# Group norms moved into the stages' clearing and loading blocks, and deformable layers whose first offsets come from four rows

## The chip, the cores and the metric

The kernel runs on one core of a Trainium2 chip. The metric is the device time of the whole kernel in microseconds (us); lower is better. TensorE (PE) does matrix products, VectorE (DVE) and ScalarE (ACT) elementwise work, GpSimd (POOL) clearing and some transfers, SyncE (SP) issues most of the transfers (DMAs).

## The reference

`x` is [4, 32, 64, 64] float32. Four residual stages follow one another, each on a group norm (32 groups of one channel, so one mean and one variance for each image and channel):

```python
x = x + L0(_gn(x))   # axial attention
x = x + L1(_gn(x))   # aggregation of 3x3 patches by similarity, then a two-layer product; contains a second group norm
x = x + L2(_gn(x))   # depthwise 5x5 convolutions at half and quarter size make a 5x5 kernel for each image and channel, which is applied to the norm
x = x + L3(_gn(x))   # seven deformable 3x3 convolutions

def _layer(x, ow, ob, dw, g, b):                 # one deformable layer
    offset = _conv2d(x, ow, ob)                  # 18 channels: dy and dx for 9 taps
    y = _deform_conv2d(x, offset, dw)            # bilinear samples at the moved taps, times dw
    return relu(g * batch_norm(y) + b)           # mean and variance over images and pixels
out_1 = L(1, L(0, x)); s = out_1 + L(4, x)
return L(3, L(2, s)) + L(5, s) + L(6, s)
```

## The kernel before

The 128 partitions hold 4 images x 32 channels; `x` ([128, 4096]) stays on chip. Each stage has a tag that begins its tiles' names: a (attention), b (aggregation), c (dynamic kernels), d (tiles common to the deformable layers), and e0, e4, e1, e2, e5, e6, e3 for the seven layers in the order in which they run. Engines run their own instruction lists and meet at semaphores; a `Block` is a stretch of program whose end all engines wait for.

**Between the stages.** `instance_norm` (L93) is a Block of its own: eight statistics of 512 columns on DVE (L103), a square root on ACT, then the scaled copy (L110) into the stage's padded tile. It stands behind a Block in which POOL clears whole padded tiles and SP loads constants. In stage b this Block clears `gp` (L762) and `sums`; then come the norm into `gp`, a Block that copies it to `prod` (L781), a second `instance_norm` of `prod`, and the Block with the rest, whose first steps are another scaling pass (L786) and the square `sq`. In stage c POOL clears five padded tiles and `wk` while SP issues 29 loads, four of them `wk_t` (L1088), which wait for the clearing; behind the norm POOL multiplies the taps into diagonal matrices (`spread_taps`, L1095), with which PE does the convolutions `t1`. In stage d the two pads are cleared and constants loaded, then the norm goes into the first pad.

**A deformable layer** (`window_sample`) works on the 64 rows as 16 strips of four rows, 16 tiles to a strip. Layers 0, 1, 2 and 3 are `fresh`: the first to read their source, they turn it on PE into a window table, which SP stores to DRAM (L1402); layers 4, 5 and 6 find the table there. The opening of every layer:

1. PE convolves rows in chunks of eight rows (L1465, nine taps of 128x512 each; a matmul of the program is two in the trace). ACT keeps a chunk with its bias (`keep_conv`), in two halves of four rows.
2. The offsets of the first part (`PARTS[0]`, strips 0 and 1, so chunk 0) go to a DRAM scratch: two images from SP's queue (L1369), two from POOL's. They come back transposed into `offa`, by five loads of SP (L1388) and eight of POOL; for the layers that are not fresh SP then issues the window loads (L1361). The ninth tap goes another way: DVE spreads it (`spread_last_tap`), PE turns it (`turn_last_tap`, L1481), DVE keeps it in `offb` (L1658).
3. DVE subtracts the places from the offsets (`shift`, L1683), makes the hat functions (`make_hats`) and multiplies them into weights: `wtb` for the ninth tap and four quads `wta` for the others (L1703).
4. PE turns the weights (L1496 for the ninth tap, L1501 for the rest), ACT copies them to `wsel`, PE multiplies them with the windows (L1519), and so on through 17 sweeps of two halves. The turn on L1496 of a sweep is called its b turn here. Later parts of the offsets are convolved, stored and loaded between sweeps; chunks 3 to 7 are convolved from `stack`, a copy of the rows that POOL's queue loads.

## Time and profile before

| | us |
|---|---|
| median of three runs (lowest, highest) | 4140.04 (4137.9, 4140.67) |
| profiled execution, its own time | 4133.46 |
| its span in the trace | 4131.7 |
| busy: PE, DVE, ACT, POOL | 3212.2, 2924.6, 1834.3, 301.5 |
| stage a / b / c / d begins | 0 / 726 / 1036 / 1266 |

Stage d is seven layers of 401 to 406 us. A busy share is a mean over stages whose limits differ, so the rows below are taken stage by stage. In a row of the timeline the first number is the time from the start of the span.

### The profile page before, as it was taken

To read this page: it belongs to the slowest core of one execution; us is meant where nothing else is said; L and a number is where in the kernel's file an instruction comes from. 1 tells how busy PE (TensorE), PEld (TensorE's weight loads), DVE (VectorE), ACT (ScalarE), POOL (GpSimd) and SP (SyncE) were. 2 spreads that over 40 slices of the span, in tenths; PEclk is the share of its full clock that TensorE was granted. 3 is DMA by queue.
4 is the path that set the end of the run, shared out by engine and by line. 5 is a ranking of instruction groups with operands and counts; after the bars stand their busy time and mean duration, and the time that the engine had idled before them with its cause. 6 is when DMAs were issued, how large, how long until landed. Compare 5 with 4: busy or idle time off the path is not lost. (4 is left out here: it accounts for less than half of the span.)

```text
span 4131.7 us, 87431 instructions
## 1 busy us (share of the span) xinstructions
PE 3212.2 (78%) x37273; PEld 2362.4 (57%) x37273; DVE 2924.6 (71%) x3681; ACT 1834.3 (44%) x2892; POOL 301.5 (7%) x513
## 2 busy tenths in 40 slices
PE   1478885402555999799979997999799879988997
PEld 1255553001233777477757774777477747766775
DVE  5888885667785778377747774777568657865785
ACT  1244454001001556355635663556356535654564
POOL 0000000000102200120011001100210021002100
PEclk6688887756777999899989998999899989999998
DMA  4000001035002321242123213321331133114311
GB/s 121 1 2 2 2 2 44 5 78 119 6 0 69 78 69 56 41 94 58 49 70 85 66 41 80 79 63 40 65 88 54 36 77 82 52 33 100 80 51 49
DMA packets 149391, 225.98 MB, mean 55 GB/s; under 512 B 118656, under 2 KB 123476, under 8 KB 132530
## 3 DMA queue, kind: packets, MB, share of 16 engines
q1 hardware_dynamic: 133746, 183.74, 17.6%
q0 software_dynamic: 15232, 36.29, 4.0%
q8 instruction: 313, 5.13, 0.5%
q14 instruction: 100, 0.82, 0.1%
HBM read 157.63 MB, written 24.83 MB: 44 GB/s over the span
## 5 line engine op out<-in xcount | busy, mean ns | idle before, releaser
L514 PE MATMUL a_lg_ps<-a_rmat,a_strings 96*128 96x512 f32 x256 | 160.7, 777 | 79.7 <-DVE top_x L593 46.4
L1703 DVE TENSOR_TENSOR e4s_wta<-e4s_hats 128x640 f32<-128x640 f32 x204 | 154.7, 818 | 34.6 <-PE e4s_turn_ps L1501 34.6
L1703 DVE TENSOR_TENSOR e0s_wta<-e0s_hats 128x640 f32<-128x640 f32 x204 | 154.7, 818 | 34.4 <-PE e0s_turn_ps L1501 34.4
L1703 DVE TENSOR_TENSOR e5s_wta<-e5s_hats 128x640 f32<-128x640 f32 x204 | 154.7, 819 | 34.4 <-PE e5s_turn_ps L1501 34.4
L1703 DVE TENSOR_TENSOR e2s_wta<-e2s_hats 128x640 f32<-128x640 f32 x204 | 154.7, 819 | 34.3 <-PE e2s_turn_ps L1501 34.3
L1703 DVE TENSOR_TENSOR e1s_wta<-e1s_hats 128x640 f32<-128x640 f32 x204 | 154.7, 818 | 34.4 <-PE e1s_turn_ps L1501 34.4
L1703 DVE TENSOR_TENSOR e3s_wta<-e3s_hats 128x640 f32<-128x640 f32 x204 | 154.7, 819 | 34.3 <-PE e3s_turn_ps L1501 34.3
L1703 DVE TENSOR_TENSOR e6s_wta<-e6s_hats 128x640 f32<-128x640 f32 x204 | 154.7, 819 | 34.3 <-PE e6s_turn_ps L1501 34.3
L1599 ACT COPY e1s_wsel<-e1s_turn_ps 120x1024 f32<-120x1024 f32 x136 | 135.7, 1018 | 56.9 <-PE e1s_turn_ps L1501 56.9
L1599 ACT COPY e2s_wsel<-e2s_turn_ps 120x1024 f32<-120x1024 f32 x136 | 135.7, 1018 | 56.6 <-PE e2s_turn_ps L1501 56.6
L1599 ACT COPY e0s_wsel<-e0s_turn_ps 120x1024 f32<-120x1024 f32 x136 | 135.7, 1018 | 56.2 <-PE e0s_turn_ps L1501 56.1
L1599 ACT COPY e4s_wsel<-e4s_turn_ps 120x1024 f32<-120x1024 f32 x136 | 135.6, 1018 | 55.8 <-PE e4s_turn_ps L1501 55.7
L1599 ACT COPY e6s_wsel<-e6s_turn_ps 120x1024 f32<-120x1024 f32 x136 | 135.7, 1019 | 55.7 <-PE e6s_turn_ps L1501 55.7
L1599 ACT COPY e5s_wsel<-e5s_turn_ps 120x1024 f32<-120x1024 f32 x136 | 135.6, 1019 | 55.5 <-PE e5s_turn_ps L1501 55.5
L1599 ACT COPY e3s_wsel<-e3s_turn_ps 120x1024 f32<-120x1024 f32 x136 | 135.6, 1018 | 55.1 <-PE e3s_turn_ps L1501 55.1
L469 ACT COPY a_pt<-a_turn_ps 128x512 f32<-128x512 f32 x128 | 69.1, 587 | 198.8 <-PE a_turn_ps L525 198.8
L514 PEld LDWEIGHTS a_lg_ps<-a_rmat,a_strings 96*128 96x128 f32 x256 | 56.1, 239 | 173.2 <-DVE top_x L593 80.5
L1501 PE MATMUL e2s_turn_ps<-d_ident,e2s_wta 128*120 128x128 f32 x1088 | 145.0, 283 | 3.4 <-DVE e2s_wta L1703 3.4
L1501 PE MATMUL e1s_turn_ps<-d_ident,e1s_wta 128*120 128x128 f32 x1088 | 144.9, 283 | 3.4 <-DVE e1s_wta L1703 3.4
L1501 PE MATMUL e0s_turn_ps<-d_ident,e0s_wta 128*120 128x128 f32 x1088 | 143.9, 281 | 3.2 <-DVE e0s_wta L1703 3.2
L1501 PE MATMUL e4s_turn_ps<-d_ident,e4s_wta 128*120 128x128 f32 x1088 | 144.0, 282 | 2.6 <-DVE e4s_wta L1703 2.6
L1501 PE MATMUL e5s_turn_ps<-d_ident,e5s_wta 128*120 128x128 f32 x1088 | 142.9, 280 | 3.9 <-DVE e5s_wta L1703 3.9
(662 smaller groups left out, 7953.0 us busy)
## 6 DMA issues: line engine op xcount, KB each, us to landing
b_wb<-pixel_weights_scratch SPq DMA_DIRECT2D x36, 512.0 KB
e0s_win<-windows_scratch SPq DMA_DIRECT2D x51, 320.0 KB
e4s_win<-windows_scratch SPq DMA_DIRECT2D x51, 320.0 KB
e1s_win<-windows_scratch SPq DMA_DIRECT2D x51, 320.0 KB
e2s_win<-windows_scratch SPq DMA_DIRECT2D x51, 320.0 KB
e5s_win<-windows_scratch SPq DMA_DIRECT2D x51, 320.0 KB
e6s_win<-windows_scratch SPq DMA_DIRECT2D x51, 320.0 KB
e3s_win<-windows_scratch SPq DMA_DIRECT2D x51, 320.0 KB
```

Source lines behind the costliest of these rows:

```text
L469: act.copy(pt[:, 4 * k:4 * k + 4, :], turn_ps[:, k % 2, :].rearrange("p (m n) -> p m n", n=P)).then_inc(turned_copied, 1)
L514: pe.matmul(lg_ps[:, e % 2, :], strings[0:96, e * P:(e + 1) * P], rmat[0:96, e * CH:(e + 1) * CH], start=True, stop=True).then_inc(lg_read ...
L1501: step = pe.transpose(turn_ps[0:WIN, k % 2, j, n * P:(n + 1) * P], wta[:, quad % 2, (2 * ((u - 1) % 2) + j) * B + n, :], ident[:, :])
L1599: act.copy(view(wsel[0:WIN, h % 2, 2 * (u - 1), 0, :], 0, [[COLS, 2 * B], [1, P]]), turn_ps[0:WIN, k % 2, :, :].rearrange("p a (n f) -> p ...
L1703: step = dve.tensor_tensor(view(to, a * 40, [[WIN, m], [Q, WR], [1, Q]]), view(hat, 0, [[HATS, m], [1, WR], [0, Q]]), view(hat, WR + Q * a ...
```

## The change

The stages: `centre` (DVE) and `root_of` (ACT) do the norm inside the Block that clears and loads, and `frame` clears only the borders of the padded tiles. In stage b the norm goes straight to `prod`, ACT places it in `gp`, and the second norm's scaling is folded with the weights into one pass. In stage c DVE waits for loads and clearing ahead of the first convolution.

The layers: the first part of the offsets is one strip (four rows) instead of two; the first convolution is done in two halves of 256 columns, in different banks; chunk 1 is convolved from `stack`, whose twelve loads POOL issues ahead of its stores; the loads of the first offsets go from SP's queue to ACT's; `turn_last_tap(1)` stands ahead of the first turns; DVE makes the ninth tap's hats and products first, then four tiles, then the other twelve; `shift(1)` stands behind the first strip's products, and now needs the second part's offsets.

```diff
-def instance_norm(nc, st, x, out, tag=""):
...
+def frame(pool, pad, r0, r1, c0, c1, sem):
+
+    rows, cols = pad.shape[1], pad.shape[2]
+    for part in (pad[:, 0:r0, :], pad[:, r1:rows, :], pad[:, r0:r1, 0:c0], pad[:, r0:r1, c1:cols]):
+        pool.memset(part, 0.0).then_inc(sem, 1)
+
+
+def centre(dve, link, x, out, stats, mv, rstd, ready, root, clear=None):
+
+    for c in range(NCH):
+        link(dve, dve.bn_stats(stats[:, c, :], x[:, c * CH:(c + 1) * CH]))
+    link(dve, dve.bn_aggr(mv[:, :], stats[:, :, :]))
+    dve.tensor_scalar(rstd[:, :], mv[:, 1:2], EPS, None, ALU.add).then_inc(ready, 1)
+    dve.wait_ge(root, 1)
+    link(dve, dve.reciprocal(rstd[:, :], rstd[:, :]))
+    if clear is not None:
+        dve.wait_ge(clear[0], clear[1])
+    if out is not None:
+        xin = x if len(out.shape) == 2 else x.rearrange("p (h w) -> p h w", w=W)
+        return dve.tensor_scalar(out, xin, mv[:, 0:1], rstd[:, 0:1], ALU.subtract, ALU.mult)
+
+
+def root_of(act, rstd, ready, root):
+
+    act.wait_ge(ready, 1)
+    act.activation(rstd[:, :], rstd[:, :], ACT.Sqrt).then_inc(root, 1)
...
-            pool.memset(gp[:, :, :], 0.0).then_inc(zero, 1)
-            pool.memset(sums[:, :, :], 0.0).then_inc(zero, 1)
-            pool.wait_ge(zero, 2)
...
-    instance_norm(nc, st, x[:, :], inner)
...
+            frame(pool, gp, 1, H + 1, 1, W + 1, zero)
+            frame(pool, sums, 1, H + 1, 1, W + 1, zero)
+
         @block.vector
         def _(dve):
-            link(dve, dve.tensor_copy(prod[:, 0, :, :], inner))
-    instance_norm(nc, st, flat, normx[:, :], "n")
-    with nc.Block() as block:
-        @block.vector
-        def _(dve):
-            link(dve, dve.tensor_scalar(normx[:, :], normx[:, :], gnw[:, 0:1], gnw[:, 1:2], ALU.mult, ALU.add))
-            dve.tensor_tensor(sq[:, :, :], inner, inner, ALU.mult).then_inc(copied, 1)
+            centre(dve, link, x[:, :], flat, stats, mv, rstd, ready, root).then_inc(centred, 1)
+            dve.wait_ge(centred, 1)
+            dve.tensor_tensor(sq[:, :, :], prod[:, 0, :, :], prod[:, 0, :, :], ALU.mult).then_inc(copied, 1)
+            centre(dve, link, flat, None, nstats, nmv, nrstd, nready, nroot)
+            dve.wait_ge(loads, 16 * 9)
+            link(dve, dve.tensor_tensor(scale[:, 0:1], nrstd[:, :], gnw[:, 0:1], ALU.mult))
+            link(dve, dve.tensor_tensor(scale[:, 1:2], nmv[:, 0:1], scale[:, 0:1], ALU.mult))
+            link(dve, dve.tensor_tensor(scale[:, 2:3], gnw[:, 1:2], scale[:, 1:2], ALU.subtract))
+            link(dve, dve.tensor_scalar(normx[:, :], flat, scale[:, 0:1], scale[:, 2:3], ALU.mult, ALU.add))
...
+            root_of(act, rstd, ready, root)
+            act.wait_ge(centred, 1)
+            act.wait_ge(zero, 8)
+            act.copy(inner, prod[:, 0, :, :]).then_inc(placed, 1)
+            root_of(act, nrstd, nready, nroot)
...
-                pool.wait_ge(zero, 6)
...
-                sp.wait_ge(loads, 16 * n)
-        instance_norm(nc, st, x[:, :], z[:, 2:H + 2, 2:W + 2])
...
+                for t, size in ((z, H), (t1[0], S1), (t1[1], S1), (t2[0], S2), (t2[1], S2)):
+                    frame(pool, t, 2, size + 2, 2, size + 2, zero)
+                pool.memset(wk[:, :, :], 0.0).then_inc(zero, 1)
+                pool.wait_ge(loads, 16 * n_loads)
...
+                link(dve, centre(dve, link, x[:, :], z[:, 2:H + 2, 2:W + 2], stats, mv, rstd, ready, root))
...
+                dve.wait_ge(zero, 21)
+                dve.wait_ge(loads, 16 * n_loads)
...
-PARTS = ((0, 2), (2, 6), (6, 10), (10, 16))
+PARTS = ((0, 1), (1, 4), (4, 10), (10, 16))
...
+                    link(dve, centre(dve, link, x[:, :], inner(a), stats, mv, rstd, ready, root))
...
-        instance_norm(nc, st, x[:, :], inner(a))
...
+        def load_offsets(eng, k):
+            s0, s1 = sweeps(k)
+            if k == 0:
+                eng.wait_ge(stored_there, 16 * (B // 2))
+            eng.wait_ge(off_stored[k], 16 * (B if k else B // 2))
...
-                load_offsets(0)
...
                 store_offsets(1)
-                load_offsets(1)
+                load_offsets(sp, 1)
                 for i in range(2, TILES_Y):
-                    if i in (4, 7):
-                        store_offsets((4, 7).index(i) + 2)
+                    if i in (3, 7):
+                        store_offsets((3, 7).index(i) + 2)
                     sp.wait_ge(selected, TILES_X // 2 * (i - 1))
                     load_windows(i)
-                    if i in (4, 7):
-                        load_offsets((4, 7).index(i) + 2)
+                    if i in (3, 7):
+                        load_offsets(sp, (3, 7).index(i) + 2)
...
                 pool.memset(offb[:, :, :, :], 0.0).then_inc(cleared, 1)
+                load_stack(1)
                 i0, i1 = PARTS[0]
                 part, ni = region(0)
-                pool.wait_ge(conv_kept, 2 * (i1 // 2))
+                pool.wait_ge(conv_kept, i1)
...
+                for c in stacks[1:]:
+                    pool.wait_ge(conv, 2 if c == 3 else c)
+                    load_stack(c)
...
-                convolve(0, range(TAPS))
+                def convolve_rows(half, sem):
+                    for tap in range(TAPS):
+                        first = half * Q + tap // 3
+                        step = pe.matmul((y_ps, sel_ps)[half][:, 0, half * ROWPX:(half + 1) * ROWPX], ow[:, tap, :],
+                                         src[:, first:first + Q, tap % 3:tap % 3 + W], start=(tap == 0), stop=(tap == TAPS - 1))
+                    step.then_inc(sem, 1)
+
+                convolve_rows(0, conv_begun)
+                if not fresh:
+                    convolve_rows(1, conv)
...
                 turn_last_tap(0)
+                if fresh:
+                    convolve_rows(1, conv)
                 for c in range(1, 3):
                     convolve(c, range(TAPS))
+                turn_last_tap(1)
...
-                keep_conv(0)
+                keep_conv(0, (0,))
                 if fresh:
                     for g in range(0, SCOLS, 2):
                         keep_table(act, act.copy, g)
+                else:
+                    keep_conv(0, (1,))
+                load_offsets(act, 0)
+                if fresh:
+                    keep_conv(0, (1,))
                 for c in range(1, 3):
...
-                shift(0)
-                make_hats(0)
+                shift(0, TILES_X)
+                make_hats(0, TILES_X)
+                products_b(0)
+                shift(0, 0, 4)
+                make_hats(0, 0, 4)
+                products_a(0, 0)
+                spread_last_tap(1)
+                shift(0, 4, TILES_X)
+                make_hats(0, 4, TILES_X)
                 for i in range(TILES_Y):
-                    products_b(i)
-                    products_a(i, 0)
+                    if i:
+                        products_b(i)
+                        products_a(i, 0)
...
-                    if i + 1 < TILES_Y:
+                    if 0 < i < TILES_Y - 1:
                         shift(i + 1)
                         make_hats(i + 1)
-                    if i in (0, 2, 6):
-                        spread_last_tap((0, 2, 6).index(i) + 1)
+                    if i in (2, 6):
+                        spread_last_tap((2, 6).index(i) + 2)
...
+                    if i == 0:
+                        shift(1)
+                        make_hats(1)
```

On PE, at the opening of layer e4 (not fresh; `y_ps` and `sel_ps` are banks, `ow` and `tall` the weights of the convolution, `last` the spread ninth tap). Before:

```order
L1465 MATMUL e4s_y_ps<-d_pad,d_ow 128x512 x9
L1481 MATMUL e4s_y_ps<-d_ident,e4s_last 64x8 x8
L1465 MATMUL e4s_y_ps<-d_pad,d_ow 128x512 x18
L1496 MATMUL e4s_turn_ps<-d_ident,e4s_wtb 120x2x8x8 x4
L1501 MATMUL e4s_turn_ps<-d_ident,e4s_wta 120x128 x16
```

After:

```order
L1571 MATMUL e4s_y_ps<-d_pad,d_ow 128x256 x9
L1571 MATMUL e4s_sel_ps<-d_pad,d_ow 128x256 x9
L1506 MATMUL e4s_y_ps<-d_ident,e4s_last 64x8 x4
L1484 MATMUL e4s_y_ps<-e4s_stack,d_tall 32x512 x12
L1490 MATMUL e4s_y_ps<-d_pad,d_ow 128x512 x9
L1506 MATMUL e4s_y_ps<-d_ident,e4s_last 64x8 x12
L1521 MATMUL e4s_turn_ps<-d_ident,e4s_wtb 120x2x8x8 x4
L1526 MATMUL e4s_turn_ps<-d_ident,e4s_wta 120x128 x16
```

The first nine wide matmuls have become twice nine of half the width, chunk 1 has moved to the stack, and the twelve turns of the second part's ninth tap now stand ahead of the first b turn.

On DVE, at the same place (hats and products of the first strip). Before:

```order
L1650 COPY e4s_last<-e_y 128x256 x2
L1658 COPY e4s_offb<-e4s_y_ps 64x32 x2
L1683 TENSOR_TENSOR e4s_hats<-e4s_offa,d_hatk 128x64x10
L1687 TENSOR_TENSOR e4s_hats<-e4s_offb,d_hatk 128x8x10
L1683 TENSOR_TENSOR e4s_hats<-e4s_offa,d_hatk 128x64x12
L1687 TENSOR_TENSOR e4s_hats<-e4s_offb,d_hatk 128x8x12
L1694 SCALAR_TENSOR_TENSOR e4s_hats<-e4s_hats 128x1584
L1695 TENSOR_SCALAR e4s_hats<-e4s_hats 128x1584
L1703 TENSOR_TENSOR e4s_wtb<-e4s_hats 128x8x40 x3
L1703 TENSOR_TENSOR e4s_wta<-e4s_hats 128x16x40 x6
```

After:

```order
L1743 TENSOR_TENSOR e4s_hats<-e4s_offb,d_hatk 128x8x10
L1743 TENSOR_TENSOR e4s_hats<-e4s_offb,d_hatk 128x8x12
L1750 SCALAR_TENSOR_TENSOR e4s_hats<-e4s_hats 128x176
L1751 TENSOR_SCALAR e4s_hats<-e4s_hats 128x176
L1759 TENSOR_TENSOR e4s_wtb<-e4s_hats 128x8x40 x3
L1738 TENSOR_TENSOR e4s_hats<-e4s_offa,d_hatk 128x16x10
L1738 TENSOR_TENSOR e4s_hats<-e4s_offa,d_hatk 128x16x12
L1750 SCALAR_TENSOR_TENSOR e4s_hats<-e4s_hats 128x352
L1751 TENSOR_SCALAR e4s_hats<-e4s_hats 128x352
L1759 TENSOR_TENSOR e4s_wta<-e4s_hats 128x16x40 x3
L1696 COPY e4s_last<-e_y 128x384 x2
L1738 TENSOR_TENSOR e4s_hats<-e4s_offa,d_hatk 128x48x10
```

The ninth tap's work needs no loaded offsets and now stands ahead of the first row that does; the first quad of four tiles stands ahead of the other twelve, with the spreading of the second part's ninth tap between them.

On ACT, at the same place, after the change:

```order
L1628 ACTIVATE e_y<-e4s_y_ps,d_ob 128x4x16x4
L1628 ACTIVATE e_y<-e4s_sel_ps,d_ob 128x4x16x4
L1394 DMA e4s_offa<-offsets_scratch 48x8x16
L1389 DMA e4s_offa<-offsets_scratch 4x8x16
L1389 DMA e4s_offa<-offsets_scratch 12x8x16
L1628 ACTIVATE e_y<-e4s_y_ps,d_ob 128x4x16x4 x4
```

Before it were six ACTIVATE in a row there; the five loads (two more stand between these) now hold the keeping of chunks 1 and 2 behind them.

## Rows read from the trace of the kernel before

**Rows 1.** Stretch of layer e0: stretch, us, busy by engine, PE clock, DMA share, GB/s

```profile
1500.00:1650.00 150.00, 145.09 (x1810) 118.18 (x1807) 123.52 (x180) 95.68 (x152) 0.00 (x0) 1.00 0.18 54
```

**Rows 2.** Timeline, start of stage b: start, busy us, engine, line; idle before and releaser

```profile
726.42 3.73 POOL L762 MEMSET b_gp<- 128x4356 f32 x1 [590.29 <-POOLq L70]
...
734.32 5.79 DVE L103 BATCH_NORM_STATS2 b_gstats<-top_x 128x6 f32<-128x512 f32 x8 [8.91 <-PEq L759]
...
744.12 2.29 DVE L781 COPY b_prod<-b_gp 128x4096 f32<-128x4096 f32 x1 [0.53 <-PEq L97]
...
746.92 5.79 DVE L103 BATCH_NORM_STATS2 b_ngstats<-b_prod 128x6 f32<-128x512 f32 x8 [0.51 <-PEq L778]
...
756.71 2.41 DVE L786 TENSOR_SCALAR b_normx<-b_normx,b_gnw 128x4096 f32<-128x4096 f32 x1 [0.52 <-PEq L97]
```

**Rows 3.** Timeline, start of stage c, and its last diagonal matrix alone

```profile
1048.24 2.74 SPq L1088 DMA_DIRECT2D c_wk<-wk_t  x4
...
1053.79 5.79 DVE L103 BATCH_NORM_STATS2 c_gstats<-top_x 128x6 f32<-128x512 f32 x8 [18.09 <-PEq L1066]
...
1063.65 10.41 POOL L1095 TENSOR_TENSOR c_diag<-c_ident,c_wt 128x1280 f32<-128x1280 f32 x3 [17.54 <-ACTq L1092]
...
1072.08 20.62 PE L1153 MATMUL c_banks<-c_t,c_diag 128*128 128x512 f32 x40 [37.10 <-DVEq L1124]
...
1093.13 1.22 DVE L1128 TENSOR_TENSOR c_t<-c_t,c_banks 128x1024 f32<-128x1024 f32 x1
...
1187.84 2.33 POOL L1095 TENSOR_TENSOR c_diag<-c_ident,c_kern 128x1280 f32<-128x1280 f32 x1 [113.78 <-DVEq L1141]
```

**Rows 4.** Timeline, stage d: the norm and the first convolution

```profile
1288.45 5.79 DVE L103 BATCH_NORM_STATS2 d_gstats<-top_x 128x6 f32<-128x512 f32 x8 [22.61 <-PEq L70]
...
1298.23 10.55 PE L1465 MATMUL e0s_y_ps<-d_pad,d_ow 128*128 128x512 f32 x18 [36.62 <-PEq L97]
```

**Rows 5.** Timeline, opening of layer e4 (not fresh)

```profile
1699.39 9.66 PE L1465 MATMUL e4s_y_ps<-d_pad,d_ow 128*128 128x512 f32 x18 [9.02 <-PEq L70]
...
1714.44 0.34 SPq L1388 DMA_DIRECT2D e4s_offa<-offsets_scratch  x1
...
1716.27 2.56 SPq L1361 DMA_DIRECT2D e4s_win<-windows_scratch  x6
...
1729.28 0.83 DVE L1683 TENSOR_TENSOR e4s_hats<-e4s_offa,d_hatk 128x640 f32<-128x640 f32 x1 [17.32 <-DMA e4s_offa<-offsets_scratch]
...
1734.19 1.29 DVE L1703 TENSOR_TENSOR e4s_wtb<-e4s_hats 128x320 f32<-128x320 f32 x3
...
1753.83 0.22 DVE L1658 COPY e4s_offb<-e4s_y_ps 64x64 f32<-64x64 f32 x1 [2.83 <-PE e4s_y_ps L1481]
...
1756.72 0.65 PE L1496 MATMUL e4s_turn_ps<-d_ident,e4s_wtb 128*120 128x128 f32 x4
```

**Rows 6.** Windows, PE clock in that opening (columns as in rows 1)

```profile
1700.00:1702.00 2.00, 2.00 (x3) 0.67 (x2) 0.00 (x0) 0.00 (x0) 0.00 (x0) 0.50 0.00 0
```

**Rows 7.** Timeline, opening of layer e2 (fresh)

```profile
2508.69 9.49 PE L1465 MATMUL e2s_y_ps<-d_pad,d_ow 128*128 128x512 f32 x18 [11.77 <-PEq L70]
...
2523.44 2.69 SPq L1402 DMA_DIRECT2D windows_scratch<-e2s_wsel  x3
...
2532.07 2.54 SPq L1361 DMA_DIRECT2D e2s_win<-windows_scratch  x6
...
2536.61 0.83 DVE L1683 TENSOR_TENSOR e2s_hats<-e2s_offa,d_hatk 128x640 f32<-128x640 f32 x1 [12.81 <-DMA e2s_offa<-offsets_scratch]
...
2540.46 3.79 SPq L1369 DMA_DIRECT2D offsets_scratch<-e_y  x4
...
2550.50 0.33 SPq L1388 DMA_DIRECT2D e2s_offa<-offsets_scratch  x1
...
2565.37 0.65 PE L1496 MATMUL e2s_turn_ps<-d_ident,e2s_wtb 128*120 128x128 f32 x4
```

**Rows 8.** Tile e4s_stack in that opening: its twelve loads of chunk 3

```profile
DMA to landing us min/median/max: 4.5/11.7/14.4
```

More of the change, by code:

```diff
@@ L773, in aggregation_sums @@
-    instance_norm(nc, st, x[:, :], inner)
-    flat = prod[:, 0, :, :].rearrange("p h w -> p (h w)")
-    copied, made, used, evac, summed, stored, absd = (
-        st.sem(n) for n in ("copied", "made", "used", "evac", "summed", "stored", "absd"))
-    link = Link(st.sem("link"))
-    with nc.Block() as block:
+            frame(pool, gp, 1, H + 1, 1, W + 1, zero)
+            frame(pool, sums, 1, H + 1, 1, W + 1, zero)
         @block.vector
         def _(dve):
-            link(dve, dve.tensor_copy(prod[:, 0, :, :], inner))
@@ L823, in _ @@
         def _(pe):
+            pe.wait_ge(loads, 16 * 9)
             pe.wait_ge(copied, 1)
@@ L843, in _ @@
         def _(sp):
+            sp.dma_start(pick[:, :], ins["pick"]).then_inc(loads, 16)
+            for n in range(B):
+                sp.dma_start(gnw[n * C:(n + 1) * C, 0:1], ins["gn_weight"]).then_inc(loads, 16)
+                sp.dma_start(gnw[n * C:(n + 1) * C, 1:2], ins["gn_bias"]).then_inc(loads, 16)
             sp.wait_ge(summed, NCH)
@@ L1354, in keep_table, with load @@
             copy(staging[:, 0:n, g, :], tab_banks[g % 4][:, 0:n * P].rearrange("p (b f) -> p b f", b=n)).then_inc(tab_copied[g % 2], 1)
+        def load_offsets(eng, k):
[3 more added lines that the diff above has]
+            eng.wait_ge(off_stored[k], 16 * (B if k else B // 2))
+            cols = (s1 - s0) * TILES_X
+            def load(p0, m, tap, rho, shift):
+                at = offsets[0, 0, tap, rho:rho + m, :]
+                source = bass.AP(at.tensor, at.offset + (1 + s0 - shift) * TILES_X,
+                                 [[(TILES_Y + 1) * TILES_X, m], [TAPS * PER_TILE * (TILES_Y + 1) * TILES_X, 2 * B], [1, cols]])
+                eng.dma_start(offa[p0:p0 + m, :, s0 * TILES_X:s1 * TILES_X], source).then_inc(off_loaded[k], 16)
+            at = offsets[0, 0, 0, 0:1, :]
+            source = bass.AP(at.tensor, at.offset + (1 + s0) * TILES_X,
+                             [[(TILES_Y + 1) * TILES_X, 3 * PER_TILE], [TAPS * PER_TILE * (TILES_Y + 1) * TILES_X, 2 * B], [1, cols]])
+            eng.dma_start(offa[0:3 * PER_TILE, :, s0 * TILES_X:s1 * TILES_X], source).then_inc(off_loaded[k], 16)
+            for tap in range(3, TAPS_A if k else 5):
+                ky = tap // 3
+                load(tap * PER_TILE, ky * Q, tap, (Q - ky) * Q, 1)
+                load(tap * PER_TILE + ky * Q, (Q - ky) * Q, tap, 0, 0)
         with nc.Block() as block:
```

188 lines of the change are left out of this document (85 added, 103 removed).

## The prediction

> **What bounds the kernel now.** I read the page's busy slices first: PE is at nine tenths or more in most slices behind 1266 us and far lower ahead of it, so the stages and the layers have different limits. A window in the middle of a layer shows the steady state: PE 145.09 of 150 us at a granted clock of 1.00, DVE 123.52 [rows 1]. Nothing in the change makes PE's sweeps shorter, so it can gain only where PE waits: at the starts of stages b, c and d, and in the opening of each layer. There I read the timeline. The starts are single chains: POOL clears, then DVE takes statistics, then the first real work [rows 2 to 4]. In a layer's opening PE convolves, stops for the offsets' way through DRAM, and is continuously busy only from about the second sweep. So I measure an opening from the first convolution (T0) to the b turn of sweep 1, the last row of [rows 5, 7]: 1756.72 − 1699.39 = 57.3 us in e4, 2565.37 − 2508.69 = 56.7 us in e2. What moves this row moves the end of the layer.
>
> **Stage b.** Statistics began at 734.32, the clearing at 726.42 [rows 2]. Statistics in the clearing Block can begin at about the latter: 7.90 us. The two norm Blocks' borders and the copy between go: 0.53 + 2.29 + 0.51 = 3.33 [rows 2]. The second scaling pass goes with its border, 0.52 + 2.41, for three operations on single columns, which I put at 0.2 us each, near the 0.22 of the small copy in [rows 5]: 2.33. Sum 13.6. ACT's new copy into `gp` costs nothing while it lies beside `sq` and the second statistics (5.79 us [rows 2]); without that cover it would cost about a pass of DVE, 2.4.
>
> **Stage c.** The norm's start is no term here. SP issues the last load until 1048.24 + 2.74 = 1050.98, and DVE began at 1053.79, behind their landing [rows 3]. DVE will have centred and pooled by then, and the first convolution waits for the loads, at 1053.8 as before. Then one diagonal matrix, 10.41 / 3 = 3.47 us, and PE's 20.62 for the first convolution, 0.3 for the handover: 1078.2, where DVE's next add stood at 1093.13 [rows 3]: 15.0 us. Bounds: a diagonal alone takes 2.33 [rows 3], and 4.4 if the first of three is the slow one: 14.0 to 16.1.
>
> Those two prices of the same diagonal, 3.47 beside a working DVE and 2.33 without, show POOL and DVE in each other's way. The Trainium skill, "GPSIMD Engine Reference", section "Key points", says that GpSimd shares its interfaces to on-chip memory with VectorE. By that rule statistics beside clearing run slower than their 5.79 us; if the new overlap were as bad as the diagonals' (a factor of 1.5) it would take 3 us from stages b and d each, and nothing from c, which waits for loads.
>
> **Stage d.** From the statistics at 1288.45 to the first convolution at 1298.23 [rows 4] the whole norm now lies beside the constants' loads: 9.8 us. The three stages: 13.6 + 15.0 + 9.8 = 38.4 us.
>
> **A layer that is not fresh** (three of them; e4 stands for them, e5 and e6 are within 1 us). Before, the first hats began at 29.9 us (1729.28 − 1699.39), behind the landing of `offa`; from there to the b turn of sweep 1 it took 27.4 us [rows 5]. Take the two apart.
>
> *Landing L.* Nine matmuls of half the columns: half of 9.66 is 4.8, but PE ran at half its clock at the start ([rows 6], 0.50), so up to 7; I take 5.6. ACT keeps one half instead of two, the store is issued in 1.75, and a stored offset was there about 2.5 us later, so the loads go out at about 11 where they went at 15.05 (1714.44 − 1699.39 [rows 5]). Before, the last of them landed 14.9 us behind the first issue. Now five go from ACT, half as many bytes, but the window loads (SP, 2.56 us of issue [rows 5]) go out at about 8, ahead of them, and their 2 MB are on the way together with the offsets. Bounds: 6 us for the loads (the quick stack loads' order, 4.5 [rows 8]) gives 17; 14.9 as before gives 26.4. I take L = 21, ten us of way, since window loads were also under way before, and the bytes are half.
>
> *From L to the b turn.* Off the path go the waits for the second part's ninth tap (2.83, [rows 5], and 0.51 beside it), the three `wtb` products (1.29 [rows 5]) and about 0.6 of their hats, now done ahead of the landing; only four of sixteen tiles' hats stand ahead of the first products. The split costs about 0.4 more in small operations, and PE, which idles longer ahead of the first turn, may begin at half clock, 0 to 3.7, taken as 2. 27.4 − 5.6 + 2 = 23.8.
>
> So the b turn comes at 44.8 instead of 57.3: **12.4 us** a layer. Bounds: 17 + 21.8 gives 18.5, which I cut to 16, since PE has the convolutions of chunks 1 and 2 to do first; 26.4 + 25.5 gives 5.4.
>
> PE's added work is no price: twice nine matmuls of 256 columns are nine of 512, and twelve of the stack's take the place of nine wide ones; the turns of the second part are the same instructions, 2.83 us earlier in the order than where DVE waited for them [rows 5]. They stand in PE's queue ahead of the first turn, and need the second part's keeping by ACT, which stands behind ACT's five loads; ACT is free of these by about 15, so this lies ahead of L.
>
> **A fresh layer** (four; e2 stands for them). The table's store was issued at 14.75 (2523.44 − 2508.69) and read back at 23.4 (2532.07), 8.6 later [rows 7]. The half convolution lets it start 3.9 earlier, at 10.9: stored at 19.5, windows issued until 22.0. But SP stores the second part only behind them, and `shift(1)` now stands in DVE's queue ahead of the second strip's b products and waits for that part. Before, its store began at 2540.46 and its load at 2550.50, 10.04 us later [rows 7]. So 22.0 + 10.04 = 32.1, 6.5 for the landing, 38.6; then `shift` and hats, 4.91 (1729.28 to 1734.19 [rows 5]), and the b products 1.29: about 45 against 56.7, **11.5 us**. By DVE's own chain from L = 19.5 it would be 41 to 43, so this wait is the one that ends last; about 3 us of stall stand ahead of `shift(1)`, and behind it queue the second strip's products, for which PE waits. Bounds: 13 where the wait is hidden, 8 where the store is no earlier.
>
> **The sum.** 3 x 12.4 + 4 x 11.5 = 83; with 38.4 it is 121. Against the profiled execution, 4133.5 us of its own time, that leaves 4012; the median of the runs is 6.5 above that execution, so the forecast for a median is **4018 us**. Its own range is 3998 to 4040: every stage a little better and the layers at 16 and 13 us give about 4000; each layer 3 us worse gives 4040.
>
> **The rivals.**
>
> *The first offsets queue behind the stack.* POOL issues twelve stack loads, 1 MB, ahead of its two stores; each takes it half a microsecond, so its store cannot be issued before about 6.5, and in the profile such loads landed up to 14.4 us after their issue, 11.7 in the median [rows 8]. For it: the loads of ACT wait for both queues' stores. Against it: no window loads are under way at that moment, as there were for [rows 8]. If the stores land 5.5 us later, a layer that is not fresh gains 7.1 and a fresh one, which is covered in part, 7.9: 53 instead of 83, so 4049, and 4045 to 4075 with the landing still later. The Trainium skill, "DMA: Bandwidth & Descriptors", section "Issuing engines are not separate DMA queues", says that transfers from several engines run on the same 16 DMA engines and interleave, so that issuing from ACT saves only issue time. By that rule the offsets, the stack and the windows share one road; it speaks for this rival, and half of that delay would be 4033.
>
> *The openings give nothing.* If the sweeps behind were limited by something that the earlier start doesn't move, the part boundaries for instance, only 38 would remain: 4102. Against it: PE is busy 97% in [rows 1] with no DMA wait.
>
> *Slower.* `shift(1)` waited for nothing of its own before, since both strips were of the first part; now it waits for a second trip through DRAM, in the middle of DVE's queue. It decides if that part lands about 56 us behind T0 instead of 38.6: then each layer loses 5.5 us and the stages' gain is spent. At 60 the time is 4172. For it: SP's store of this part stands behind six window issues, and the way took 10 us before the load could even start [rows 7]. Against it: 17 us of room.
>
> *The change doesn't do what it says* is only possible in stage c, where the norm is hidden by loads anyway; the gain there comes from the diagonals, as worked out.
>
> **How the numbers follow.** Forecast 0.66, the queue behind the stack 0.24, nothing from the openings 0.04, slower 0.03, the rest 0.03 (between the cases, faster). The likeliest gives 4018. A range of 3998 to 4062 takes in the forecast's own and the lower half of the second case. About 0.2% (8 us) is what a measurement of this kernel tells from no change; every case but one is faster by more than that: faster 0.96, same 0.01, slower 0.03.
>
> **What the profile after would show.** Right: statistics of b within 1 us of the clearing's start and no copy to `prod` on DVE; in c the first diagonal beside the last loads' landing; the first convolution of stage d about 38 us earlier; first quad's `shift` at about 20 us behind T0, the b turn of sweep 1 at about 45. Wrong: ACT's loads issued later than 13 us behind T0 with POOL's stores the last to land (the queue behind the stack); DVE idle at `shift(1)` for more than 5 us; or PE idle later in the sweeps for what the opening saved.

## The result, and the profile after

| kernel | median us | runs | ratio to before, 95% interval |
|---|---|---|---|
| before | 4138.97 | 4135.78 to 4140.67 | |
| changed | 4077.01 | 4074.58 to 4085.51 | 0.9855 [0.9838, 0.9872] |

The change is faster by 62 us, half of the 121 that were forecast, and outside the range. The profiled execution has a span of 4074.2 us. Where the time came from, by the first matmul of each stretch in the two traces:

| stretch | forecast gain | before | after | gain |
|---|---|---|---|---|
| stages b, c, d, to the first convolution | 38.4 | 571.8 | 533.6 | 38.2 |
| the four fresh layers | 46 | 1621.1 | 1607.8 | 13.3 |
| the three others | 37 | 1212.4 | 1210.4 | 2.0 |

The stages gave nearly what was worked out: 14.3 in b (13.6), 14.3 in c (15.0), 9.7 in d (9.8). The attention ahead of them ended 3.95 us earlier in this execution, by no part of the change; that is counted in none of these. The timeline of the changed kernel at the starts of b, c and d answers to [rows 2 to 4]:

```profile
722.47 5.79 DVE L103 BATCH_NORM_STATS2 b_stats<-top_x 128x6 f32<-128x512 f32 x8 [1.05 <-PEq L70]
...
743.54 2.41 DVE L784 TENSOR_SCALAR b_normx<-b_prod,b_scale 128x4096 f32<-128x4096 f32 x1
...
1029.73 3.07 SPq L1095 DMA_DIRECT2D c_wk<-wk_t  x4
...
1035.28 8.32 POOL L1103 TENSOR_TENSOR c_diag<-c_ident,c_wt 128x1280 f32<-128x1280 f32 x3 [12.45 <-DMA c_wk<-wk_t]
...
1037.70 19.73 PE L1168 MATMUL c_banks<-c_t,c_diag 128*128 128x512 f32 x40 [20.95 <-POOL c_diag L1103]
1038.19 22.34 DVE L1126 SCALAR_TENSOR_TENSOR c_t<-c_t,c_wt,c_t 128x1024 f32<-128x1024 f32 x14
1060.56 1.22 DVE L1143 TENSOR_TENSOR c_t<-c_t,c_banks 128x1024 f32<-128x1024 f32 x1
...
1234.38 5.79 DVE L103 BATCH_NORM_STATS2 dz_stats<-top_x 128x6 f32<-128x512 f32 x8 [1.11 <-PEq L70]
...
1256.07 4.18 PE L1571 MATMUL e0s_y_ps<-d_pad,d_ow 128*128 128x256 f32 x9 [27.13 <-PEq L70]
```

Statistics begin as the Block does and take 5.79 us beside POOL's clearing, as they did alone; in c the diagonals now wait for the last load and nothing else. But in c the add at 1060.56 waits for DVE's own fourteen taps, which end at 1060.53, and not for PE, which is done at 1057.43. These taps take 22.34 us, where they took 18.46 before: the first two, while POOL makes its diagonals, 3.23 each, and the other twelve 1.28.

The layers are another matter. In the opening of e4, against [rows 5]:

```profile
1655.05 6.45 PE L1571 MATMUL e4s_y_ps<-d_pad,d_ow 128*128 128x256 f32 x18 [9.14 <-PEq L70]
...
1664.06 2.75 SPq L1405 DMA_DIRECT2D e4s_win<-windows_scratch  x6
...
1665.91 0.32 ACTq L1394 DMA_DIRECT2D e4s_offa<-offsets_scratch  x1
...
1669.56 5.91 POOL L1447 DMA_DIRECT2D e4s_stack<-d_pad  x12
1669.69 10.65 SPq L1413 DMA_DIRECT2D offsets_scratch<-e_y  x4
...
1686.03 0.59 DVE L1738 TENSOR_TENSOR e4s_hats<-e4s_offa,d_hatk 128x160 f32<-128x160 f32 x2 [17.47 <-DMA e4s_offa<-offsets_scratch]
...
1709.71 0.65 PE L1521 MATMUL e4s_turn_ps<-d_ident,e4s_wtb 128*120 128x128 f32 x4 [1.22 <-DVE e4s_wtb L1759]
```

The first offsets are asked for at 10.9 us behind T0 (15.05 before), as forecast, and land at 31.0, later than before (29.9). The last to land are not the same loads, though. Before, they were POOL's, of which there are six (not eight, as the description ahead has it): issued until 1717.5 and up to 11.7 us under way, so until 29.8 us behind T0.

```profile
L1436 POOL DMA_DIRECT2D e4s_offa<-offsets_scratch x6: 561/568/610, 1714.6 to 1717.5; - x6
...
DMA to landing us min/median/max: 2.0/3.4/11.7
```

In the changed kernel POOL's six are there by 25.1, and the five on ACT's queue end last:

```profile
L1466 POOL DMA_DIRECT2D e4s_offa<-offsets_scratch x6: 568/576/634, 1666.1 to 1669.0; - x6
...
DMA to landing us min/median/max: 4.1/9.2/11.1
```

The windows went out ahead of them and the stack's loads of chunk 3 just behind. From the landing to the b turn of sweep 1 it takes 23.7 us (23.8 forecast). In the fresh layer e2, against [rows 7]:

```profile
2456.32 6.88 PE L1571 MATMUL e2s_y_ps<-d_pad,d_ow 128*128 128x256 f32 x18 [11.75 <-PEq L70]
...
2475.53 0.59 DVE L1738 TENSOR_TENSOR e2s_hats<-e2s_offa,d_hatk 128x160 f32<-128x160 f32 x2 [4.96 <-DMA e2s_offa<-offsets_scratch]
...
2479.39 8.79 SPq L1413 DMA_DIRECT2D offsets_scratch<-e_y  x4
...
2494.66 0.33 SPq L1394 DMA_DIRECT2D e2s_offa<-offsets_scratch  x1
...
2499.89 0.82 DVE L1738 TENSOR_TENSOR e2s_hats<-e2s_offa,d_hatk 128x640 f32<-128x640 f32 x1 [7.41 <-DMA e2s_offa<-offsets_scratch]
...
2506.15 1.11 PE L1521 MATMUL e2s_turn_ps<-d_ident,e2s_wtb 128*120 128x128 f32 x4 [8.59 <-DVE e2s_wtb L1759]
2507.19 3.99 PE L1484 MATMUL e2s_y_ps<-e2s_stack,d_tall 96*32 96x512 f32 x24
```

Here the first landing is early, 19.2 us (19.5 forecast). But the second part's way took from 2479.39 to 2499.89: `shift(1)` waits 7.41 us for it (3 forecast), and PE 8.59. The b turn comes at 49.8 instead of 45, and PE starts again at half clock (1.2 of 2.4 GHz, the lower of its two levels): 1.11 us for the b turn, which takes 0.65 at full clock, and 3.99 for the 24 matmuls behind it, which take 2.78.

### The profile page after: what moved, and what is told of

It reads as the page before. It is cut to its first block and busy times, and to the rows that moved or that the text cites. A ratio compares the mean times of both kernels' runs of the same rounds, so it can differ in the third digit from the quotient of the medians.

```text
span 4074.2 us, 88290 instructions
## 1 busy us (share of the span) xinstructions
PE 3186.0 (78%) x37441; PEld 2373.2 (58%) x37441; DVE 2930.4 (72%) x3724; ACT 1839.9 (45%) x2893; POOL 327.4 (8%) x624
## 5 line engine op out<-in xcount | busy, mean ns | idle before, releaser
L1640 ACT COPY e3s_wsel<-e3s_turn_ps 120x1024 f32<-120x1024 f32 x136 | 135.5, 1018 | 51.3 <-PE e3s_turn_ps L1526 51.3
L1640 ACT COPY e1s_wsel<-e1s_turn_ps 120x1024 f32<-120x1024 f32 x136 | 135.5, 1018 | 51.3 <-PE e1s_turn_ps L1526 51.3
L1640 ACT COPY e0s_wsel<-e0s_turn_ps 120x1024 f32<-120x1024 f32 x136 | 135.5, 1018 | 51.3 <-PE e0s_turn_ps L1526 51.3
L1037 PE MATMUL b_banks<-b_acc,b_w 128*128 128x512 f32 x32 | 16.6, 651 | 162.6 <-DVE b_acc L1011 162.6
L1526 PE MATMUL e6s_turn_ps<-d_ident,e6s_wta 128*120 128x128 f32 x1088 | 143.3, 281 | 0.4 <-DVE e6s_wta L1759 0.4
```

The source lines that it names most:

```text
L1037: pe.matmul(banks[:, k % 4, :], w1[:, hf, :], af[:, c * CH:(c + 1) * CH], start=True, stop=True).then_inc(h_mm, 1)
L1526: step = pe.transpose(turn_ps[0:WIN, k % 2, j, n * P:(n + 1) * P], wta[:, quad % 2, (2 * ((u - 1) % 2) + j) * B + n, :], ident[:, :])
L1640: act.copy(view(wsel[0:WIN, h % 2, 2 * (u - 1), 0, :], 0, [[COLS, 2 * B], [1, P]]), turn_ps[0:WIN, k % 2, :, :].rearrange("p a (n f) -> p ...
```

## The experiments

All ratios are to the kernel before, run on the same chip; the rows come from several chips, so one row is compared with another by the ratios. L is the start of the first hats from loaded offsets, b1 the b turn of sweep 1, both in us behind the layer's first convolution; a value for "others" is the range over e4, e5, e6.

| kernel | median | ratio, 95% interval | L others | b1 others | b1 fresh |
|---|---|---|---|---|---|
| changed | 4077.0 | 0.9855 [0.9838, 0.9872] | 30.7 to 31.8 | 54.7 to 55.4 | 47.4 to 49.8 |
| stages_only | 4096.6 | 0.9903 [0.9884, 0.9923] | 29.6 to 30.3 | 57.7 to 58.3 | 55.4 to 58.1 |
| layers_only | 4116.2 | 0.9941 [0.9919, 0.9963] | 29.8 to 31.9 | 53.2 to 55.8 | 49.0 to 50.1 |
| offsets_first | 4055.6 | 0.9799 [0.9780, 0.9818] | 22.6 to 23.7 | 47.0 to 48.4 | 49.0 to 50.5 |
| part1_first | 4058.6 | 0.9801 [0.9776, 0.9827] | 29.9 to 31.0 | 53.9 to 55.1 | 47.4 to 48.2 |
| both_first | 4038.3 | 0.9768 [0.9752, 0.9784] | 22.8 to 25.6 | 47.1 to 49.2 | 43.6 to 47.3 |
| turn_split | 4065.7 | 0.9835 [0.9818, 0.9851] | 30.0 to 31.4 | 53.3 to 55.6 | 49.1 to 49.9 |
| stack_late | 4057.8, one run | | 23.6 to 23.9 | 46.9 to 47.4 | 49.2 to 50.7 |
| both_held | 4070.4 | 0.9839 [0.9818, 0.9860] | 15.1 to 15.3 | 48.3 to 49.1 | 47.8 to 50.0 |
| old_layers_held | 4056.5 | 0.9799 [0.9778, 0.9821] | 20.5 to 21.4 | 49.9 to 51.3 | 52.4 to 54.5 |
| all_first | 3994.0 | 0.9666 [0.9648, 0.9685] | 15.9 to 16.2 | 38.2 to 41.5 | 42.4 to 43.7 |
| best_stack_early | 4011.9 | 0.9705 [0.9684, 0.9726] | 14.8 to 16.2 | 42.9 to 44.7 | 46.0 to 47.6 |
| best_unsplit | 4009.0 | 0.9700 [0.9682, 0.9717] | 15.1 to 16.6 | 38.3 to 40.7 | 42.4 to 43.2 |

**Each half alone.** stages_only takes `window_sample` and the parts from the kernel before:

```diff
-PARTS = ((0, 1), (1, 4), (4, 10), (10, 16))
+PARTS = ((0, 2), (2, 6), (6, 10), (10, 16))
```

> The changed kernel with the layers as before (the old window_sample and the old four parts): only the norms beside clearing and loading. Theory (the stages paid what was forecast, the layers did not): 38 us off, about 4101 us, ratio 0.991; statistics of stage b within 1 us of the clearing, the first convolution of layer e0 about 38 us earlier, every layer's opening as before (b turn of sweep 1 at 56 to 57 us). Rival (the gain of the stages is partly one of chance between executions, or the clearing beside statistics slows DVE): 30 us or less.

layers_only is the other half, the kernel before with that line and `window_sample` of the change.

> The kernel before with only the new layers (window_sample and parts), the norms as before. Theory: the seven layers together give 12 to 22 us, ratio 0.995 to 0.997; fresh layers' b turn of sweep 1 at 48 to 50 us behind the first convolution, the others' at 54 to 56. Rival (the layers lose because of what the stages' change does to them, the engines' state at their start): 40 us or more without it.

The halves give 40 and 24 us by their ratios; 0.9903 x 0.9941 is 0.9845, within the change's own interval. So they add, and the missing time is in the layers alone: 24 where 83 was forecast, a little above the 12 to 22 that the expectation gave.

**The layers that are not fresh: who holds up the first offsets.** offsets_first gives these loads back to SP, ahead of the windows:

```diff
                 if fresh:
                     sp.wait_ge(stored, 16 * 3)
+                else:
+                    load_offsets(sp, 0)
...
-                load_offsets(act, 0)
+                if fresh:
+                    load_offsets(act, 0)
```

> The changed kernel, but in the three layers that are not fresh the five loads of the first offsets go back from ACT's queue to SP's, ahead of the window loads. Theory 1 (on a queue of their own these loads share the DMA engines packet by packet with 2 MB of windows, ahead of which they stood before): the first offsets land at 22 to 26 us behind the first convolution instead of 31, the b turn of sweep 1 comes at 46 to 50 instead of 55, three layers give 15 to 25 us. Theory 2 (the loads of chunk 3 into the stack on POOL's queue hold them up): landing stays at 29 or later, no gain. Theory 3 (PE's later turns of the second part's ninth tap set the b turn): landing earlier, b turn as before at 54 or later. Fresh layers unchanged.

stack_late leaves them on ACT's queue and holds POOL's loads instead:

```diff
+                if not fresh:
+                    pool.wait_ge(off_loaded[0], 16 * 5)
                 for c in stacks[1:]:
```

> The changed kernel, but in the layers that are not fresh POOL issues the loads of chunk 3 into the stack only once ACT's five loads of the first offsets have landed. Theory 1 (the windows alone hold up those loads): landing stays at 27 to 31 us behind the first convolution, as the windows' packets last until 25. Theory 2 (the stack's packets do it): landing at 22 to 25. Either: the fresh layers unchanged.

Both bring the landing from 31 to 23 or 24: theory 1 holds in the first, theory 2 in the second, and neither alone is the answer. both_held does the two, and lets the windows wait for POOL's six loads as well:

```diff
                 else:
                     load_offsets(sp, 0)
+                    sp.wait_ge(loaded_there, 16 * 6)
...
+                if not fresh:
+                    pool.wait_ge(off_loaded[0], 16 * 5)
+                    pool.wait_ge(loaded_there, 16 * 6)
                 for c in stacks[1:]:
```

> offsets_first, and in the layers that are not fresh the window loads wait for POOL's six loads of the first offsets and the stack's loads of chunk 3 wait for all eleven: nothing else is under way with the first offsets. Theory (windows and stack each add about 7 to 8 us to their landing: 31 with both, 23 to 24 with either): landing at 16 to 18 us behind the first convolution in e4, e5 and e6. The b turn of sweep 1 then depends on the second part's offsets, whose store still stands behind the windows in SP's queue: if shift(1) waits for them it comes at 45 to 47, no earlier than in offsets_first; if it doesn't, at 40 to 42. Rival (the landing has a floor of its own near 22): 22 or more. Fresh layers unchanged.

The landing is at 15.1. So of 31 us the windows and the stack together make up 16. They are not two halves of one kind. In best_stack_early, shown below, the stack's loads go out as early as in the changed kernel and the windows only behind the second part's stores, and the landing is at 14.8 to 16.2. POOL's six loads show the difference, first in offsets_first, where the windows go out beside them and one of the six lands last of all, then in best_stack_early, with the stack's twelve loads right behind them:

```profile
L1468 POOL DMA_DIRECT2D e4s_offa<-offsets_scratch x6: 568/576/639, 1669.5 to 1672.3; - x6
...
DMA to landing us min/median/max: 1.9/3.3/10.4
```

```profile
L1468 POOL DMA_DIRECT2D e4s_offa<-offsets_scratch x6: 563/576/614, 1664.7 to 1667.5; - x6
...
DMA to landing us min/median/max: 1.9/2.0/2.1
```

So the windows hold up the first offsets by themselves (8 us in stack_late), and the stack adds 7 where the windows are under way already; without them it adds nothing.

Yet in both_held the b turn comes at 49, no earlier than in offsets_first, and by the ratios the kernel is 17 us slower than that one (4 by the profiled executions). The timeline of both_held in e4:

```profile
1655.74 5.66 PE L1577 MATMUL e4s_y_ps<-d_pad,d_ow 128*128 128x256 f32 x18 [9.31 <-PEq L70]
...
1670.84 2.33 SPq L1405 DMA_DIRECT2D e4s_win<-windows_scratch  x6
1670.84 0.59 DVE L1745 TENSOR_TENSOR e4s_hats<-e4s_offa,d_hatk 128x160 f32<-128x160 f32 x2 [2.39 <-DMA e4s_offa<-offsets_scratch]
...
1673.21 13.99 SPq L1413 DMA_DIRECT2D offsets_scratch<-e_y  x4
...
1693.35 0.33 SPq L1394 DMA_DIRECT2D e4s_offa<-offsets_scratch  x1
...
1698.60 0.83 DVE L1745 TENSOR_TENSOR e4s_hats<-e4s_offa,d_hatk 128x640 f32<-128x640 f32 x1 [8.16 <-DMA e4s_offa<-offsets_scratch]
...
1704.87 1.11 PE L1527 MATMUL e4s_turn_ps<-d_ident,e4s_wtb 128*120 128x128 f32 x4 [9.34 <-DVE e4s_wtb L1766]
```

Behind the windows SP needs 13.99 us to issue four stores of the second part; `shift(1)` then waits 8.16 us. The wait that the first offsets left is taken up by the second ones.

**The fresh layers: the second part.** part1_first, in these layers:

```diff
+                    store_offsets(1)
                     sp.wait_ge(stored, 16 * 3)
-                for i in range(2):
-                    load_windows(i)
-                store_offsets(1)
-                load_offsets(sp, 1)
+                    load_windows(0)
+                    load_offsets(sp, 1)
+                    load_windows(1)
+                else:
+                    for i in range(2):
+                        load_windows(i)
+                    store_offsets(1)
+                    load_offsets(sp, 1)
```

> The changed kernel, but in the four fresh layers SP stores the second part's offsets ahead of the window loads and loads them between the first and the second strip's windows. Theory 1 (the wait of shift(1) for the second part, which stood behind 2 MB of windows, is what set the b turn of sweep 1): its landing falls from 44 us behind the first convolution to 31 to 35, the 7 us of waiting on DVE go, b turn of sweep 1 at 42 to 45 instead of 49, 15 to 25 us over four layers. Theory 2 (the wait only hides another, the windows): DVE's wait goes, PE then waits for windows, b turn at 48 or later, under 5 us in all. Layers that are not fresh unchanged.

The ratio falls from 0.9855 to 0.9801, some 20 us, as theory 1 says, but not in the way that it says: `shift(1)` begins about where it did, at 41 to 42 us, and the b turn at 47.4 to 48.2 is not the 42 to 45 it forecast. In e2 DVE no longer waits there for the offsets; PE waits for the windows, and then runs at half clock (1.96 us for eight turns that take 1.09):

```profile
2490.73 1.19 PE L1549 MATMUL e2s_sel_ps<-e2s_wsel,e2s_win 120*32 120x144 f32 x16 [3.39 <-DMA e2s_win<-windows_scratch]
2491.85 1.96 PE L1531 MATMUL e2s_turn_ps<-d_ident,e2s_wta 128*120 128x128 f32 x8
```

Most of the gain comes later: without the 8.6 us of idling PE is at full clock behind the b turn, and from it to that of sweep 3 it takes 45.2 us in e2 instead of 48.4.

> offsets_first and part1_first in one kernel: first offsets ahead of the windows in the layers that are not fresh, the second part's offsets ahead of them in the fresh ones. Theory (each repairs its own layers): the gains add, some 20 us each below the changed kernel's 4077, about 4036, ratio 0.975. Rival (part of each was chance between executions): 4045 to 4060.

both_first, the two edits together, gives 0.0087 of the 0.0110 that they give apart: between the two expectations.

**The clock behind the ninth tap's turns.** turn_split changes the main loop of PE, with `turn_last_tap` doing one side at a time:

```diff
-                    if (h, u) in ((5, 1), (13, 1)):
-                        turn_last_tap(2 + (5, 13).index(h))
+                    if h in (5, 13) and u in (0, 1):
+                        turn_last_tap(2 + (5, 13).index(h), (u,))
```

> The changed kernel, but the turns of the third and fourth part's ninth tap, 48 matmuls of 8 columns in one run on PE, are done in two runs of 24, one select and one turn apart. Theory (in the changed kernel PE's granted clock falls to 0.50 near 93 to 97 us behind the first convolution in five of seven layers, behind that run, where it stays at 1.00 before the change with runs of 32): no fall there, from the b turn of sweep 1 to that of sweep 3 it takes 45 to 46 us in every layer instead of 48.4, some 10 to 13 us in all. Rival (the fall comes from the longer wait at the layer's start, not from the run): unchanged, 47 to 49 us in the fresh layers.

In the changed kernel, and in turn_split, the stretch of layer e2 behind these turns (columns as in rows 1):

```profile
2548.60:2554.60 6.00, 6.00 (x83) 4.86 (x83) 3.88 (x8) 1.66 (x3) 0.00 (x0) 0.72 0.16 26
```

```profile
2546.00:2552.00 6.00, 6.00 (x100) 4.94 (x98) 2.38 (x6) 2.58 (x5) 0.00 (x0) 1.00 0.33 66
```

The fall at that place is in five of seven layers of the changed kernel and in none of turn_split. The fourth part has such a run in the kernel before, too: behind it the clock falls in six of seven layers there, in all seven of the changed kernel, and in none of turn_split. The ratio goes from 0.9855 to 0.9835, with intervals that overlap. In the profiled executions turn_split's layers are 19.7 us shorter from the last b turn ahead of the first run on, and 8 us longer ahead of it, where the edit changes nothing. But the fresh layers still need 48 us from the b turn of sweep 1 to that of sweep 3, where 45 to 46 was forecast: there the clock is at half rate at about 45 to 56 us, behind PE's wait for `shift(1)`. Both causes are real; the expectation put all of it on the first. Nor does the run bring the fall each time: part1_first keeps it, and in its four fresh layers, where PE no longer waits so long, the clock doesn't fall behind the third part's run; in old_layers_held, below, it falls behind no run. What else decides is not shown.

**The version that beats both.** all_first has both_first's orders, `turn_split`, and two edits more: the second part goes ahead of the windows in every layer, and the stack's loads wait for the first windows:

```diff
+                if not fresh:
+                    load_offsets(sp, 0)
+                store_offsets(1)
                 if fresh:
                     sp.wait_ge(stored, 16 * 3)
-                for i in range(2):
-                    load_windows(i)
-                store_offsets(1)
-                load_offsets(sp, 1)
+                load_windows(0)
+                load_offsets(sp, 1)
+                load_windows(1)
...
+                pool.wait_ge(loaded[0], 16 * PHASES)
                 for c in stacks[1:]:
```

> A version meant to beat both: both_first, and in the layers that are not fresh the second part's offsets too go ahead of the windows, the stack's loads of chunk 3 wait for the first strip's windows, and the ninth tap's turns are split as in turn_split. If contention among the loads was the whole loss: first offsets at 17 to 20 us behind the first convolution in every layer, b turn of sweep 1 at 40 to 44, 45 us from there to sweep 3, about 4010 to 4020 us, ratio 0.969 to 0.972. If windows that come later now hold PE: b turn at 46 or later, about 4035.

3994 us, better than expected. In e2's opening PE is at full clock and busy 22 of 25 us, and SP's four stores, ahead of the windows, take 3.22 us to issue:

```profile
2443.13 3.22 SPq L1413 DMA_DIRECT2D offsets_scratch<-e_y  x4
```

```profile
2443.00:2468.00 25.00, 22.25 (x228) 14.81 (x226) 22.38 (x39) 12.62 (x20) 5.92 (x12) 1.00 0.63 137
```

Two kernels take one edit of it back. best_stack_early drops the wait for `loaded[0]`:

> all_first, but the stack's loads of chunk 3 go out when they did in the changed kernel, without waiting for the first strip's windows. Theory (the stack's 1 MB is one of the loads that hold up the offsets and the first windows): the first strip's windows come later, the b turn of sweep 1 at 43 to 47 us behind the first convolution instead of 38 to 44, 15 to 35 us slower than all_first, 4010 to 4030. Rival (the order on SP's queue alone does it): within 8 us of 3994.

best_unsplit drops the split:

> all_first with the ninth tap's turns of the third and fourth part in one run of 48 each again. If the fall of the clock behind that run is its own doing: it appears near 85 to 95 us in several layers again, 7 to 15 us slower than all_first. Rival (it falls only where PE waited long before the second sweep, which it no longer does): no fall, within 8 us of 3994.

They are 16 and 14 us slower by the ratios. In best_stack_early the b turns come later, as its theory has it, but the first offsets don't: L is what it was. PE waits there for the windows, in e2 2.85 us. In best_unsplit the clock falls behind the run of 48 in three of seven layers (e4, e1, e2), in all_first in none, as the first theory has it. But that is not the whole difference. The layers of the two profiled executions differ by 15.9 us, and 7.5 of these lie behind the last b turn ahead of the run; 10.2 lie in sweep 1, which the edit doesn't touch, and the b turns came 1.8 earlier. What made sweep 1 slower is not shown, so the split is worth 7 or 8 us by these traces, and not 14.

**The old opening with the same care.** old_layers_held is stages_only with the loads held apart:

```diff
                 load_offsets(0)
                 if fresh:
                     sp.wait_ge(stored, 16 * 3)
+                sp.wait_ge(off_loaded[0], 16 * 5)
+                sp.wait_ge(loaded_there, 16 * 6)
...
+                pool.wait_ge(loaded[0], 16 * PHASES)
                 for c in range(3, NCH):
```

> stages_only (the layers as before, first offsets from eight rows), but the window loads wait for the first offsets, and the stack's first loads for the first strip's windows. Theory 1 (most of what all_first gains comes from loads that no longer meet, not from the four rows): 4030 us or less. Theory 2 (the old opening is held by its own chain, eight rows of convolution and 27 us from the landing to the b turn of sweep 1): landing at 20 to 22 us in the layers that are not fresh instead of 30, unchanged in the fresh ones, where the window loads already come late; b turn of sweep 1 at 48 to 51 and 56; 15 to 25 us off stages_only's 4097, about 4075.

Between the theories: the layers that are not fresh behave as theory 2 says, but the fresh ones gained too (L from 28 or 29 to 24 or 25). Three waits in the old opening are worth some 40 us, which is more than the whole change to the layers gave (24 us); 33 of them are there at the b turns. From here to all_first it is 55 us by the ratios. In that lie the four rows, the order of the second part's offsets and the split, and no run takes them apart.

## Why the prediction was wrong, by its steps

Of the 83 us forecast for the layers, 15 arrived in the profiled execution. At the b turns of the three layers that are not fresh 31 are missing (6 instead of 37), at those of the four fresh ones 15 (31 instead of 46), and 22 were lost behind the b turns.

- **Stages: right in sum**, 38.2 for 38.4, and by itself stages_only gives 40. In b and d the step that left out POOL's hindrance to DVE held: statistics took 5.79 us. In c the path was another than forecast. The sum went from the diagonal through PE to DVE's add; PE was done 22.2 us behind the landing instead of 24.4, and DVE's own taps ended last, slowed beside POOL's diagonals, at 25.3. That 15.0 came close to 14.3 is luck in part. The Trainium skill, "GPSIMD Engine Reference", section "Key points", names as what contends DVE instructions "in a 2-port perf mode or with two SBUF inputs" (SBUF is the on-chip memory); the prediction left this half of the sentence out. The trace agrees with it: statistics read one tensor and were not slower, while the taps read two and took 3.23 us each beside POOL, and 1.28 without.
- **Landing L, not fresh: wrong**, and the largest miss: 21, with bounds of 17 and 26.4, against 31. The upper bound assumed that fewer bytes asked for earlier land no later after their issue than before. But the 14.9 us carried over were those of POOL's six loads, which are not the ones that moved; SP's five stood in the same queue ahead of the windows and were there by then. On ACT's queue the five had no place ahead of anything. The prediction saw the windows go out first and priced them as before; it didn't count the stack's second megabyte, chunk 3, which follows right behind the first offsets and lands among them once the windows hold these up. The Trainium skill, "DMA: Bandwidth & Descriptors", section "Issuing engines are not separate DMA queues" (transfers from all engines interleave on the same 16 DMA engines), was cited for the rival and halved; the landings agree with it: 31 with windows and stack, 23 to 24 with the stack held back, 15 with neither.
- **From L to the b turn: right in size**, 23.7 for 23.8 in e4, in part by luck: the items named as off the path add up to 5.2 and not 5.6, and the 2 us allowed for half clock were no new price, as PE's first 16 turns took 3.67 us before and 3.62 after. In their place DVE waited twice for PE's turns, 0.47 and 1.06 us. It holds only while the first landing ends last: in both_held it is 34.
- **The second part, fresh: the right wait, mis-sized.** `shift(1)` was forecast to bind, with its landing at 38.6; it was 43.6, since SP's store of that part and the way to its load took 15.3 us, not 10.04. I carried the 10.04 over from a place where the windows had been issued 8 us before. DVE's wait of 6.2 to 7.4 us there is one of the signs of being wrong that the prediction named. The prediction's L of 19.5 for these layers was the time at which the table is stored, with no sum of its own; that 17.2 to 19.6 was measured is luck.
- **"What moves this row moves the end of the layer": wrong.** In e2 the b turn came 6.9 us earlier and the layer ended 2.7 earlier. Of the 22 us lost so in seven layers, 7 lie in sweep 1 of the fresh ones, where PE goes on at half clock behind its wait. The other 15 lie around the third part's ninth tap: its run grew from 32 turns to 48, which costs 0.94 us in each layer at full clock, 6.6 in all, and in five layers the clock fell behind it. The prediction priced the clock once, ahead of the first turn, and left out that turns move from ahead of the b turn to behind it.
- **The rivals.** The queue behind the stack (0.24) reached up to 4075, nearest to 4077, but by luck: it named a late first landing by another mechanism, which did not happen, as the stack's first loads landed about 2 us behind their issue and POOL's stores as fast. "The openings give nothing", with 4102, was 25 us off; in the layers that are not fresh it is what happened, by another way.

Three more of its sums are off by little and change no step: 11 + 14.9 is 25.9 and not 26.4, 57.3 - 44.8 is 12.5 and not 12.4, and seven layers that are 9 us later give about 4168 and not 4172.

## What to carry to other kernels

A small transfer that something waits for wants its place ahead of the bulk: here moving it to a queue of its own took that place away, and bytes already under way, whoever issued them, set its landing; bulk that was issued behind it cost it nothing as long as nothing else held it up. When a wait is shortened, follow the next item in the same engine's order with the same care; here the first offsets landed at 15 us in both_held and the b turn still came at 49, as the second ones were now the last. And count an opening's gain at the end of the layer, as idling there can be paid for again in the clock.

## What the runs showed of the hardware

- The first offsets landed at 31 us with windows and stack under way, at 23 to 24 with the stack held back (stack_late) or with five of the eleven loads ahead of the windows (offsets_first), at 15 with neither (both_held), and at 14.8 to 16.2 with the stack alone (best_stack_early).
- Four DMA issues on SP took 3.22 us ahead of the windows. Right behind the windows, with the stack's loads under way as well, they took 10.65, 13.29 and 13.99, and with the stack's loads held back 4.60 (stack_late).
- 48 matmuls of 8 columns in one run were followed by a stretch at a granted clock of 0.72 (half clock in part of it) in e2 and by such a fall in five of the changed kernel's seven layers; two runs of 24 were not in any (1.00). Kernels that keep the run show from none to seven falls in seven layers.
- DVE's taps with two tensor inputs took 22.34 us beside POOL's diagonals and 18.46 before; batch statistics, with one, took 5.79 with and without POOL's clearing beside them.
